# Two attention layers and two feed-forward layers: bulk loads behind the stacked queries, and work moved between engines and blocks

**Profiler page.** How to read it: one execution, slowest core, us unless ns; L and a number is a source line. 1 busy time by engine, 2 the same in 40 slices (tenths; PEclk the granted TensorE clock), 3 DMA queues, 4 the chain that set the end, 5 groups by cost and what they waited for, 6 DMA issues and landing times. The chain is left out here.

```text
span 244.2 us, 4003 instructions; the slowest of 8 cores (237.1 to 244.2 us)
## 1 busy us (share of the span) xinstructions
PE 188.5 (77%) x1543; PEld 134.6 (55%) x1552; DVE 142.8 (58%) x315; ACT 96.7 (40%) x198; POOL 112.4 (46%) x136
## 2 busy tenths in 40 slices
PE   7249677049679729886899989999960799999995
PEld 2128453016445316533778457677850498988882
DVE  4692873027657555397598768757620356277564
ACT  2013479007437304605354846665430326432221
POOL 8971429800029943003006999999999100000000
PEclk9957997759999968799999999999995569999999
DMA  5999999910000000001999700000000000000000
GB/s 117 255 319 345 294 293 313 286 57 3 0 1 3 0 0 0 3 0 26 270 299 306 242 1 0 3 0 3 1 3 0 0 0 3 0 3 1 3 0 21
DMA packets 12328, 21.20 MB, mean 87 GB/s; under 512 B 2308, under 2 KB 8070, under 8 KB 12054
## 3 DMA queue, kind: packets, MB, share of 16 engines
q1 hardware_dynamic: 10374, 19.48, 25.9%
q0 software_dynamic: 1008, 0.69, 1.3%
q10 hardware_dynamic: 928, 0.79, 1.2%
HBM read 20.72 MB, written 0.33 MB: 86 GB/s over the span
## 5 line engine op out<-in xcount | busy, mean ns | idle before, releaser
L501 DVE TENSOR_REDUCE NM<-pair 128x2 bf16<-128x512 f32 (+1 forms) x24 | 15.9, 687 | 21.5 <-PE pair L641 13.5
L901 POOL TENSOR_TENSOR kv_room<-kv_room 128x512 bf16<-128x512 f32 x6 | 6.6, 1118 | 36.7 <-SPq L1027 17.0
L442 ACT ACTIVATE PT<-pair 128x512 f32<-128x512 f32 x24 | 12.8, 600 | 21.4 <-PE pair L665 21.1
L1666 PE MATMUL d<-zm,WB 128*128 128x256 bf16 x168 | 19.3, 273 | 0.3 <-DVE zm L1542 0.3
L1666 PEld LDWEIGHTS d<-zm,WB 128*128 128x128 bf16 x168 | 16.3, 98 | 2.3 <-issue 0.5
L367 POOL TENSOR_SCALAR raw<-raw,inv 128x704 f32<-128x704 f32 x4 | 3.3, 845 | 23.9 <-DVE inv L519 23.9
L901 POOL TENSOR_TENSOR WB<-WB 128x448 bf16<-128x448 f32 x16 | 14.3, 936 | 0.0
L1090 ACT ACTIVATE E<-c,bias,rq 128x512 f32<-128x512 f32 x16 | 12.3, 774 | 4.9 <-DVE bias L1177 4.9
L1186 DVE TENSOR_TENSOR ropeT<-c,ropeT 128x512 bf16<-128x512 f32 x16 | 10.7, 685 | 5.6 <-ACT ropeT L1098 5.6
L1329 PE MATMUL c<-kv_room,ropeT 128*128 128x128 bf16 x192 | 13.0, 218 | 1.3 <-DVE ropeT L1186 1.2
L1329 PEld LDWEIGHTS c<-kv_room,ropeT 128*128 128x128 bf16 x192 | 11.7, 96 | 2.8 <-DVE ropeT L1186 1.8
(11 more groups left out here) (303 smaller groups left out, 494.6 us busy)
## 6 DMA issues: line engine op xcount, KB each, us to landing
WB<-WB_in SPq DMA_DIRECT2D x1, 3584.0 KB, 17.2
WQ<-WQ_in SPq DMA_DIRECT2D x1, 2048.0 KB, 17.2
WO<-WO_in SPq DMA_DIRECT2D x1, 2048.0 KB, 22.9
WG<-WG_in SPq DMA_DIRECT2D x1, 1792.0 KB, 18.7
WDA<-WDA_in SPq DMA_DIRECT2D x1, 1792.0 KB, 24.6
raw<-w12T_in SPq DMA_DIRECT2D x1, 1408.0 KB, 14.2
WA<-WA_in SPq DMA_DIRECT2D x1, 1024.0 KB, 26.4
WD<-WD_in SPq DMA_DIRECT2D x1, 896.0 KB, 19.9
```

The lines of the kernel that those rows point to most:

```text
L442: act.activation(exps(g)[:, i, :], bank[i][:, :], ACT.Exp).then_inc(s_e, 1)
L501: v.tensor_reduce(out, src, AX.X, ALU.max, negate=True).then_inc(s_fa, 1)
L901: return g.tensor_tensor(half(words, 1), words_f32(words), half(words, 0), ALU.subtract)
L1666: mm = pe.matmul(lora(m, w), half(p.WB[:, w, t, m * P:(m + 1) * P, :], x), zm[:, y, w, t, :], start=(i == 0), stop=(i == 3 * ET1 - 1))
```

**Old kernel.**

| engine | busy us | share | instructions |
|---|---|---|---|
| PE | 188.5 | 77% | 1543 |
| DVE | 142.8 | 58% | 315 |
| ACT | 96.7 | 40% | 198 |
| POOL | 112.4 | 46% | 136 |

**Patch.**

- DMA order: x first; w12 and w3 wait for `wq`; all other bulk weights are issued behind the reads of the stacked queries. SP, not POOL, issues the writes and reads of `parked_q`, which now has both halves: groups 2 and 3 of half 0 and groups 4 to 7 of half 1. PE stacks only groups 0 and 1.
- The three extra rows of groups 2 to 7 are filled by one ACT instruction ahead of the first square root.
- In the loop, `turn` stands ahead of `turn_maxima` and `product`, and DVE's `attended` behind the first maximum. DVE takes two absolute sums that ACT had.
- The context values' matmuls go from the first FFN to the first attention's end, the rounding of w3 from there to the first FFN.
- POOL splits WQ with WVC and WKC, WK and WV after the rounding; `pick` and `pickw` are built at the end of the second attention, WDA and WDB are split in the second FFN.
- Five more warming matmuls at the start, two before the first projection.

```diff
-PIECES = {"WQ": 8, "WO": 8, "WA": 4, "WG": 7}
+PIECES = {"WQ": 8, "WK": 4, "WV": 4, "WO": 8, "WA": 4, "WG": 7}
+SPLIT_ORDER = "WVC WKC WQ WK WV WO WA WG".split()
...
+IN_ATTENTION = 20
...
+                sp.dma_start(p.X[:, :, :], a["x"].rearrange("(t p) d -> p t d", p=P)).then_inc(s_x, 16)
                 sp.dma_start(wk[:, :, :], a["wk0T"].rearrange("(k p) n -> p k n", p=P)).then_inc(s_wk, 16)
-                sp.dma_start(p.X[:, :, :], a["x"].rearrange("(t p) d -> p t d", p=P)).then_inc(s_x, 16)
                 sp.dma_start(mask_i[:, :], a["mask_tok"]).then_inc(s_m, 16)
                 sp.dma_start(mask_r[KR:KR + 1, :], a["mask_row"]).then_inc(s_m, 16)
                 sp.dma_start(wv[:, :, :], a["wv0T"].rearrange("(k p) n -> p k n", p=P)).then_inc(s_wv, 16)
-                load_weights(p, sp, "WVC WKC")
+                sp.wait_ge(s_wq, 16)
                 sp.dma_start(p.w12, a["w12T"].rearrange("(k p) n -> p k n", p=P)).then_inc(p.loaded["w12"], 16)
                 sp.dma_start(p.w3, a["w3T"].rearrange("(k p) n -> p k n", p=P)).then_inc(p.loaded["w3"], 16)
-                load_weights(p, sp, "WK WV WQ")
+                for h in range(2):
+                    for x, (sem, n) in enumerate(((s_qhi, h + 1), (s_qp, 3 * h + 2), (s_qp, 3 * h + 3))):
+                        sp.wait_ge(sem, n)
+                        sp.dma_start(parked[h, x].rearrange("r j n -> j r n"), qp[:, x, h, :]).then_inc(p.loaded[f"parked{h}"], 16)
+                for h, first in ((0, HALF), (1, 0)):
+                    sp.wait_ge(p.loaded[f"parked{h}"], 48)
+                    row = 0
+                    for x in range(3):
+                        n = 2 * HD0 * sum(qx == x for qx, kx in TERMS0)
+                        src = parked[h, x, :, first:, :]
+                        sp.dma_start(Qt[row:row + n, G0 * h + first:G0 * (h + 1), :],
+                                     bass.AP(src.tensor, src.offset, [[0, n // (2 * HD0)], [G0 * S, 2 * HD0], [1, (G0 - first) * S]])).then_inc(p.loaded[f"queries{h}"], 16)
+                        row += n
+                load_weights(p, sp, "WVC WKC WQ WK WV")
+                sp.dma_start(wo[:, :, :], a["wo0T"].rearrange("(k p) n -> p k n", p=P)).then_inc(s_wo, 16)
...
-                g.wait_ge(s_eng, 9)
-                g.memset(Qt[ROW_M:ROWS, G0:2 * G0, :], 0.0).then_inc(s_fix, 1)
-                g.wait_ge(s_cols, 16)
-                g.wait_ge(s_fix, 1)
-                g.tensor_scalar(Qt[ROW_M:ROWS, G0:2 * G0, :], Qt[ROW_M:ROWS, G0:2 * G0, :], cols[ROW_M:ROWS, 4:5], None, ALU.add).then_inc(s_fix, 1)
-                g.wait_ge(s_fix, 2)
-
-                for x, (sem, n) in enumerate(((s_qhi, 2), (s_qp, 5), (s_qp, 6))):
-                    g.wait_ge(sem, n)
-                    g.dma_start(parked[x].rearrange("r j n -> j r n"), qp[:, x, 1, :]).then_inc(p.loaded["parked"], 16)
+                g.wait_ge(s_qp, 6)
...
-                g.wait_ge(p.loaded["parked"], 3 * 16)
-                row = 0
...
-                split_weights(p, g, "WVC WKC WK WV")
-                g.memset(p.pick[:, :, :, :], 0.0).then_inc(s_pick, 1)
-                g.memset(p.pickw[:, :, :], 0.0).then_inc(s_pick, 1)
...
+                split_weights(p, g, "WVC WKC WQ")
...
-                split_weights(p, g, "WQ")
+                split_weights(p, g, "WK WV")
...
+                act.wait_ge(s_cols, 16)
+                act.activation(Qt[ROW_M:ROWS, HALF:2 * G0, :].rearrange("p (a b) n -> p a (b n)", b=2), p.warm[ROW_M:ROWS, :].rearrange("p (o n) -> p o n", o=1).broadcast_to([ROWS - ROW_M, G0 - HALF // 2, 512]),
+                               ACT.Identity, bias=cols[ROW_M:ROWS, 4:5]).then_inc(s_fix, 1)
...
+                bring_table(p, act, ACT.Exp)
+                stacked("q", 1)
...
+                for s in range(G0):
+                    maximum(s, 0)
+                    if s == 7:
+                        weight_scales()
+                    if s >= 5:
+                        attended(s - 5)
+                    maximum(s, 1)
+                    maximum(s, 2)
...
+                    if s in (1, 2):
+                        v.wait_ge(p.loaded["w12"], 16)
+                        absolute(p.asum[:, 1, s - 1:s], parts[KD + s - 1])
...
-                rounded(p.w3, p.W3[:, :, :], 7)
-                tern.wait()
-                tern.add(v.tensor_scalar(p.W3[:, :, :], p.W3[:, :, :], -1.0, None, ALU.max))
...
-                keep_warm(p, pe, bank[7][:, :], 12)
+                keep_warm(p, pe, bank[7][:, :], 17)
...
+                keep_warm(p, pe, bank[7][:, :], 2)
...
                 for s in range(G0 + 2):
+                    if s == 2:
+                        pe.wait_ge(s_kk, 2)
+                        pe.wait_ge(s_fix, 1)
+                        pe.wait_ge(p.loaded["queries0"], 48)
+                    if s == HALF:
+                        pe.wait_ge(p.loaded["queries1"], 48)
+                    if 1 <= s < G0:
+                        pe.wait_ge(s_aq, (0, 1, 1, 1, 2, 2, 3, 3)[s])
                     if s < G0:
-                        if s == 2:
-                            pe.wait_ge(s_kk, 2)
-                        if s == HALF:
-                            pe.wait_ge(p.loaded["queries"], 48)
-                            pe.wait_ge(s_fix, 2)
-                        if s >= 1:
-                            pe.wait_ge(s_aq, (0, 1, 2, 3, 4, 4, 5, 5)[s])
                         maxima(s, (0, 1))
+                    if s == 0:
+                        stack("q", 1)
+                        pe.wait_ge(s_kp, 1)
+                        stack_keys(1, bank[1], s_sk)
                     if s >= 2:
                         scores(s - 2)
                     if s < G0:
                         maxima(s, (2,))
-                    if 1 <= s <= G0:
-                        turn_maxima(s - 1)
-                    if s < len(JOBS):
-                        stacks(JOBS[s])
-                    if s >= 3:
-                        product(s - 3)
+                    if s == 2:
+                        stack("k", 2)
+                        stack("k", 3)
                     if s == 6:
                         pe.wait_ge(s_ao, 2)
                         pe.wait_ge(s_eng, 9)
-                        pe.wait_ge(s_abs, len(ABS))
-                        pe.wait_ge(s_wsum, 2)
+                        pe.wait_ge(s_abs, 2)
+                        pe.wait_ge(s_wsum, 4)
                         pe.matmul(bank[7][:, S:S + 6], p.ones[:, :], p.asum[:, :, :], start=True, stop=True)
                     if s >= 4:
                         turn(s - 4)
-                turn_attended(0)
+                    if 1 <= s <= G0:
+                        turn_maxima(s - 1)
+                    if s == G0:
+                        turn_attended(0)
+                    if s == G0 + 1:
+                        pe.wait_ge(s_wo, 32)
+                        pe.wait_ge(s_aot, 1)
+                        for t in range(TB):
+                            pe.matmul(Y(t), p.ones1[:, :], bo[:, :], start=True, stop=False)
+                            pe.matmul(Y(t), AOT[:, 0, t * P:(t + 1) * P], wo[:, 0, :], start=False, stop=False)
+                    if s >= 3:
+                        product(s - 3)
                 product(G0 - 1)
                 turn(G0 - 2)
-                pe.wait_ge(s_wo, 32)
-                pe.wait_ge(s_aot, 1)
-                for t in range(TB):
-                    pe.matmul(Y(t), p.ones1[:, :], bo[:, :], start=True, stop=False)
-                    pe.matmul(Y(t), AOT[:, 0, t * P:(t + 1) * P], wo[:, 0, :], start=False, stop=False)
+                pe.wait_ge(s_cts, 2)
+                context_value(p, pe, 0, 0, 4)
                 turn(G0 - 1)
+                context_value(p, pe, 0, 4, 6)
+                context_value(p, pe, 1, 0, 2)
                 turn_attended(1)
+                context_value(p, pe, 1, 2, 4)
                 pe.wait_ge(s_aot, 2)
                 for t in range(TB):
                     pe.matmul(Y(t), AOT[:, 1, t * P:(t + 1) * P], wo[:, 1, :], start=False, stop=True).then_inc(s_y, 1)
+                context_value(p, pe, 1, 4, 6)
...
+                v.tensor_scalar(p.W3[:, :, :], p.w3, MAGIC + 1.0, MAGIC, ALU.min, ALU.subtract).then_inc(s_w3, 1)
+                v.wait_ge(s_w3, 1)
+                v.tensor_scalar(p.W3[:, :, :], p.W3[:, :, :], -1.0, None, ALU.max).then_inc(s_w3, 1)
...
-                    context_value(p, pe, t)
...
-                split_late(p, g, slice(0, None))
+                split_late(p, g, slice(0, IN_ATTENTION))
+                rank_picks(p, g, s_picks)
...
+            @block.gpsimd
+            def _(g):
+                split_late(p, g, slice(IN_ATTENTION, None))
...
+                pe.wait_ge(p.split_done, p.HAVE["WDB"])
```

(28 more changed lines are left out.)

163 lines of the change are left out of this document (67 added, 96 removed).

**After the run.** The edit saved 8.4% of the run time.

The changed kernel takes 225.21 us, median of four runs (223.57 to 239.19), beside 246.21 us for the kernel before on the same chip: ratio 0.916, 95% interval 0.893 to 0.938. Measured again in a second series it took 223.34 us (220.67 to 224.13) beside 246.48: 0.902, interval 0.897 to 0.907. The forecast was 219.2 us, range 212 to 229: the direction and the range held, the value was 6.0 us too low against the first median, 4.1 against the second.

A forecast was written before the change was run, and what follows sets the result against it. Bounds: the opening chain, PE's 10.26 us wait for queries via DRAM, loop waits for `attended`, and POOL ending blocks last. 246.0 - 21.7 (through first attention) - 1.7 - 5.2 + 1.8 = 219.2 us, range 212 to 229.

The forecast's parts named there:

- The opening: Start to last query split: ends at 21.0 us against 25.69, 4.7 earlier, with 2.8 us spent on the fix-up.
- The queries over DRAM: Stacked queries written and read back: groups 2 and 3 there at 26 us, groups 4 to 7 at 28 to 29.
- rival B: Loop does not quicken (+3.2 us) and PE falls to 1.2 GHz after the group 2 gap (+2.5): 225 us; chance 0.11.
- The tail: End of first attention: value matmuls add 0.9 us, making 15.4; next block starts at 67.7 for 89.44, -21.7 us.
- rival F: Another load, `wo` or WQ, is waited for instead of queries: still 219 us; chance within the forecast's shared 0.66.
- First FFN: First FFN block: context keys start earlier as the value matmuls have left, -1.7 us.
- Second attention: Second attention: POOL loses nine splits (9.2 us), gains the picks (3.85 us) and stays last, -5.2 us.
- Second FFN: Second FFN: nine splits delay short DVE instructions, 1.0 us on xn and hT, 2.0 on routing; +1.8 us, bounds -1 and +4.
- A: Queries' DRAM trip stays slow, group 2 at 35 and group 4 at 42: 9 us later, 228 us; chance 0.13.
- E: Query reads share engines with 10.0 MB of bulk and land with its last, 61 us: 245.2 us; chance 0.02.
- D: Opening: `cols` lands at 4.5 us, all starts 2.4 us earlier: 216.5 us; chance 0.08.
- C: Second FFN: each DVE routing op pays a POOL split, +2.2 us, 221.4 us; chance within the forecast's shared 0.66.

The follow-up runs named there:

- `hold`: Changed kernel with four groups stacked on PE, a later fix-up write, bulk weights issued only after the queries landed; reads took 8.9 us, kernel time not given.
- `fix_late`: Changed kernel with ACT's fix-up write moved from ahead of the norm's root to behind the second mask of the keys: 220.2 us.
- `all_inside`: Changed kernel with all 29 late POOL splits in the second attention and none in the second FFN: 230.3 us.

**Why the forecast was right, and 7 us too low.**

By its steps, on the core that ended last (226.42 us against 219.2):

- **The opening: the time held, in part by luck.** Fix-up 7.88 to 10.73 (forecast 6.9 to 9.7; `cols` landed 1 us later), last split 21.15 for 21.0: the root ended 1.0 us late and the chain behind it was 0.9 us shorter than forecast, though PE ran at 1.2 GHz in it. That the fix-up costs the opening 2.8 us was too little: x and its statistics were ready 4.2 us before the root, and taking it away gave 4.5.
- **The queries over DRAM: the step that failed.** Forecast: last write 21.0, three reads issued to 23.2, "landing like the first small load, 2.6 us", group 2 at 26. Measured: 29.84 on core 1, 8.7 us behind the split where 5.0 stood; 6.5 us behind it in the median. The reads were issued by 23.98, 0.8 us late. The rest, 3 us, is their landing: 5.9 us behind the last of the three issues, where 2.6 us, the time of the first small load, stood. Even without bulk behind them the reads take 8.9 us from their first issue (`hold`). The 11.9 us of the earlier trace rows was the nearer row, and the last of those three reads took longer still:

```profile
Qt<-parked_q POOLq DMA_DIRECT2D x1, 64.0 KB, 16.1
```

  The sum also has no landing of the writes. On core 1 that cost nothing, as the first read was issued 0.05 us behind the last write; with the split earlier it costs 2.8 us (`fix_late`). **+3.8 us.**
- **The pause and the clock (half of rival B).** PE stood 4.77 us, not 1, and then ran at 1.2 GHz. Groups 2 and 3 took 10.2 us instead of 9.0: **+1.2**. The other half of B fell: the pace is 3.84 us on average over iterations 4 to 6, even under the 4.05 forecast, as PE is busy nearly throughout and waits for `attended` nowhere. That the new order of the loop is what quickened it is read from these rows; no run puts the old order back.
- **The tail: +1.2.** From group 4 to the next block 33.9 us for 32.7. Four iterations took 15.2 us for 16.2, and the block followed VectorE by 0.3 us for 1.1, but the tail to VectorE's end took 18.4 us for 15.4, as PE ran at 1.2 GHz on this core. The other seven kept 2.4 GHz there and took 15.6, near the forecast; on the median core the whole stretch took 31.6. That the value matmuls lie in waits was not quite so. ACT and PE of core 1:

```profile
67.41 0.38 ACT L415 ACTIVATE OT<-pair 128x256 f32<-128x256 f32 x1 [1.71 <-PE pair L673]
...
67.77 1.70 PE L918 MATMUL pair<-WVC,CTS 128*128 128x512 bf16 x4
69.31 0.38 PE L683 MATMUL pair<-identf,OT 128*128 128x128 f32 x2
```

  The turning of group 7 has its data at 67.79 and starts 1.5 us later, behind four of them; on the other cores it is 0.67 us, where 0.15 us passes between such data and PE elsewhere in this tail. So they cost about 0.5 us at 2.4 GHz and 1.4 at 1.2. POOL was not last, `wo` was not waited for: rival F has no part in it.
- **First FFN: +1.2.** Forecast -1.7 to 22.3. Three of the eight cores took 22.0 to 22.2, and there the step is right; the others took 23.0 to 23.5. In the first 12 us of its block each of the three was granted 0.86, each of the five 0.72 to 0.77: the term left out of the sum is the clock.
- **Second attention: held,** 77.7 to 72.6, -5.2, and POOL last by 1.7 us because of the picks.
- **Second FFN: right on core 1 by luck, under-sized elsewhere.** 54.5 us for 54.8. The forecast stood on a core that took 53.0 us for this block before, where five others took 51.0. Its parts were not right: xn and hT lost 0.9 us (forecast 1.0), the routing 3.3 (forecast 2.0; five instructions of 0.72 to 1.01 us that take 0.17 to 0.23 alone). Against those 51.0 us the medians of the two executions are 2.6 and 4.1 us more, and 2.4 and 3.9 more than with no split in the block (`all_inside`): more than the forecast's 1.8, and up to about its upper bound, +4, which the Trainium skill's rule gave ("SBUF — State Buffer", section "SBUF: two separate sides": GpSimd and VectorE hold one port pair in turn, each for a whole instruction). The trace agrees with it for the five instructions, not for "every routing op": VectorE's reductions and its reciprocal kept their 0.16 to 0.20 us beside the splits.

3.8 + 1.2 + 1.2 + 1.2 - 0.3 = 7.1 of the 7.2 us by which the profiled execution missed. On the other cores less of it falls due: the median core is 218.0 to 218.5 us long, 24 us shorter than before, but the kernel's time is that of the slowest, which changes from run to run.

Of the other rivals, A (group 2 at 35) and E (landing with the bulk) fell, D fell (`cols` landed at 7.9 on core 1, at 6.5 at the earliest), and C had the right sign. Of the marks that the prediction set itself, the wait at group 2 stayed just under the 5 us that would have called it wrong, and was over the 2 us expected, on every core; the tail of 18.4 us on core 1 passed its 17, for the clock in the main.

What the runs show of the parts of the change: the splits taken out of the second attention gained; groups 2 and 3 over DRAM, the fix-up's place ahead of the root and the place of the nine splits each lost 2 to 4 us. Not tried, and so only argued from the trace: the bulk loads early again with the rest of the change, the loop's old order, the context-value matmuls back in the first FFN, and the seven warming matmuls. So what the new order of the loads is worth by itself stays open.

**To carry to other kernels.**

Price a trip through DRAM as write landing, issue, and read landing, each from a row of the same kind of transfer, never from the shortest load of the page; here 6 to 9 us, against 1.3 us of PE's own stacking of two groups. When work of GpSimd is moved, look which short VectorE instructions it will lie beside: the same nine splits cost 9 us, 3 us or nothing by their place alone. And sum the steps for the slowest core: the stretches that it spends at 1.2 GHz add to its time, here in the opening, behind the wait, in the tail and in the first FFN.
